# A recurrent layer and an attention layer: a clear and a normalisation moved, the last numerators on VectorE, six output buffers with odd sums on VectorE

## The diff under test

Three things. In the first layer, the numerator product of the last chunk of the last batch is issued by VectorE, ahead of the product with the reciprocal; all others stay on GpSimd. In the set-up of the second layer, GpSimd clears the value buffer after the second chunk's statistics and the first low half of xr, and ScalarE normalises the first chunk before it waits for the scales and loads one of them. In the output stage there are six result buffers in place of four (the four semaphores of the attention's stores serve the last four of them), and the adds of x1 alternate: even chunks on GpSimd, odd chunks on VectorE, with a semaphore for each engine.

```diff
--- before.py
+++ after.py
@@ -305,6 +305,7 @@
                         rstd_of(n + 3)
                     if left >= 1:
                         hidden_low(n + 1)
+                    if left >= 2:
                         numerator(n + 1)
 
                 chunks(pool, body)
@@ -694,6 +695,10 @@
                     if left >= 1:
                         gate_input(n)
 
+                    if left == 0:
+                        dve.wait_ge(num_done, n + 1 + 1)
+                        dve.wait_ge(sig_done, n + 1)
+                        nc.vector.tensor_tensor(out_num[:], out_num[:], sig_r[:], ALU.mult).then_inc(q_done, 1)
                     dve.wait_ge(q_done, n + 1 + 1)
                     dve.wait_ge(rden_done, 2 * n + 2)
 
@@ -1174,12 +1179,12 @@
                     nc.gpsimd.tensor_tensor(xr_half[:, 1], x_r[:], xr_half[:, 0], ALU.subtract).then_inc(xr_low, 1)
 
                 rstd_of(0)
+                rstd_of(1)
+                xr_low_of(0)
                 pool.memset(val[:], 0.0).then_inc(consts_set, 1)
                 pool.wait_ge(consts_set, 6)
                 for s in range(2):
                     pool.memset(val[:, s].rearrange("p g j h e -> p (g j h) e")[:, :, D_H:D_H + 1], 1.0).then_inc(consts_set, 1)
-                rstd_of(1)
-                xr_low_of(0)
 
                 def body(b, c, left):
                     n, s = count(b, c), c % 2
@@ -1221,9 +1226,6 @@
                     register = act.alloc_register(name)
                     act.load(register, source[0:1].bitcast(I32))
                     return register
-
-                act.wait_ge(bound_done, 12)
-                x_scale = load("b_x_scale", scale[:, X:X + 1])
 
                 def normalise(n, c, first=False):
 
@@ -1269,6 +1271,8 @@
                     nc.scalar.activation(xr_half[:, 0], x_r[:], ACT.Copy).then_inc(xr_high, 1)
 
                 normalise(0, 0, first=True)
+                act.wait_ge(bound_done, 12)
+                x_scale = load("b_x_scale", scale[:, X:X + 1])
                 xn_of(0, 0)
                 for w, halves, i in parts:
                     nc.scalar.activation(halves[:, 0], w, ACT.Copy, scale=scale[:, i:i + 1]).then_inc(w_high, 1)
@@ -1917,7 +1921,7 @@
             return ctx.enter_context(nc.semaphore(name))
 
         SLOTS, ROWS, X_ROWS = ahead.SLOTS, ahead.ROWS, ahead.X_ROWS
-        OUT, HALVES, SUMS = 4, 4, 4
+        OUT, HALVES, SUMS = 6, 4, 4
         LOADS = 16 * 2
         early_rows = 16 * (TPC - 1)
         w_o, gate, loaded = scales.w_o, ahead.gate, ahead.loaded
@@ -1927,12 +1931,12 @@
         prod = sb("d_prod", [P, OUT, TPC, DIM])
         ps_o = ctx.enter_context(nc.psum_tensor("d_ps_o", [P, SUMS, TPC, DIM], F32))
 
-        stored = [sem(f"d_stored{i}") for i in range(OUT)]
+        rows_stored = [sem(f"d_stored{i}") for i in range(OUT - ahead.OUTS)] + ahead.o_stored
         t_high = sem("d_t_high")
         t_low = sem("d_t_low")
         out_mm = sem("d_out_mm")
         prod_done = sem("d_prod_done")
-        sum_done = sem("d_sum_done")
+        sums_done = [sem(f"d_sum_done{i}") for i in range(2)]
 
         attn_v, x1_v, out_v = channel_view(d["attn"]), token_view(d["x1"]), token_view(out)
 
@@ -1941,6 +1945,11 @@
 
         def x1(s):
             return ahead.x1[:, s] if s < X_ROWS else more_x1[:, s - X_ROWS]
+
+        def stored(n):
+
+            s = n % OUT
+            return rows_stored[s], 16 * (n // OUT + 1) + (batch_stored(BATCH) if s >= OUT - ahead.OUTS else 0)
 
         def batch_stored(batches):
 
@@ -1958,13 +1967,13 @@
                 for s in range(ahead.OUTS):
                     sp.wait_ge(ahead.o_stored[s], batch_stored(BATCH))
                 for n in range(NCH):
-                    sp.wait_ge(sum_done, n + 1)
-                    sp.dma_start(out_v[n], prod[:, n % OUT]).then_inc(stored[n % OUT], 16)
+                    sp.wait_ge(sums_done[n % 2], n // 2 + 1)
+                    sp.dma_start(out_v[n], prod[:, n % OUT]).then_inc(rows_stored[n % OUT], 16)
                     if n + SLOTS < NCH:
                         sp.dma_start(attn(n % SLOTS), attn_v[n + SLOTS]).then_inc(loaded[n % SLOTS], 16)
                         sp.dma_start(x1(n % SLOTS), x1_v[n + SLOTS]).then_inc(loaded[n % SLOTS], 16)
-                for s in range(OUT):
-                    sp.wait_ge(stored[s], 16 * NCH // OUT)
+                for n in range(NCH - OUT, NCH):
+                    sp.wait_ge(*stored(n))
 
             @block.tensor
             def _(pe):
@@ -2006,20 +2015,19 @@
                         low(n + 2)
                     dve.wait_ge(out_mm, n + 1)
                     if n >= OUT:
-                        dve.wait_ge(stored[n % OUT], 16 * (n // OUT))
+                        dve.wait_ge(*stored(n - OUT))
                     nc.vector.scalar_tensor_tensor(prod[:, n % OUT], ps_o[:, n % SUMS], scales.out[:], gate[:, n], ALU.mult, ALU.mult).then_inc(prod_done, 1)
-                    if n == NCH - 1:
-
+                    if n % 2:
                         dve.wait_ge(prod_done, n + 1)
-                        dve.wait_ge(sum_done, n)
-                        nc.vector.tensor_tensor(prod[:, n % OUT], prod[:, n % OUT], x1(n % SLOTS), ALU.add).then_inc(sum_done, 1)
+                        dve.wait_ge(loaded[n % SLOTS], LOADS * (n // SLOTS + 1) + (early_rows if n % SLOTS < X_ROWS else 0))
+                        nc.vector.tensor_tensor(prod[:, n % OUT], prod[:, n % OUT], x1(n % SLOTS), ALU.add).then_inc(sums_done[1], 1)
 
             @block.gpsimd
             def _(pool):
-                for n in range(NCH - 1):
+                for n in range(0, NCH, 2):
                     pool.wait_ge(loaded[n % SLOTS], LOADS * (n // SLOTS + 1) + (early_rows if n % SLOTS < X_ROWS else 0))
                     pool.wait_ge(prod_done, n + 1)
-                    nc.gpsimd.tensor_tensor(prod[:, n % OUT], prod[:, n % OUT], x1(n % SLOTS), ALU.add).then_inc(sum_done, 1)
+                    nc.gpsimd.tensor_tensor(prod[:, n % OUT], prod[:, n % OUT], x1(n % SLOTS), ALU.add).then_inc(sums_done[0], 1)
 
 
 def build(nc, a, out):
```

## What the kernel has to compute

```python
xn = _layernorm(x)
s = _L0_attn_ref(xn, ...)          # time-mixed r, k, v; scan over time; sigmoid(r) * num / den; @ Wo
g = _silu(_L0_ffn_ref(xn, ...))    # relu(xn @ W1 + b1) @ W2 + b2
x = x + s * g
xn = _layernorm(x)
s = _L1_attn_ref(xn, ...)          # causal attention, 16 heads, latent q and kv, rotary part; @ W_O
g = _silu(_L1_ffn_ref(xn, ...))    # sigmoid(xr @ W_r) * (relu(xk @ W_k)**2 @ W_v)
x = x + s * g
```

## Baseline

| what | value |
|---|---|
| time, median of 3 runs | 2093.03 us (2091.72 to 2093.38) |
| time of the profiled execution | 2092.82 us |
| its span | 2091.1 us |
| its mean granted TensorE clock | 0.978 |
| TensorE matmul busy | 1914.7 us (92%) |
| VectorE busy | 1743.4 us (83%) |
| ScalarE busy | 1729.5 us (83%) |
| GpSimd busy | 595.8 us (28%) |

### Profiler output for the unedited kernel

The page is one execution under the profiler, slowest core; times in us unless marked ns, Lnnn a source line. Parts: engine busy times, 40 slices in busy tenths (PEclk is TensorE's granted clock), DMA queues, the critical chain, the costliest instruction groups (busy, mean ns, idle before and its releaser), DMA issues. The chain is left out here.

```text
span 2091.1 us, 53369 instructions
## 1 busy us (share of the span) xinstructions
PE 1914.7 (92%) x22950; PEld 984.0 (47%) x22950; DVE 1743.4 (83%) x2273; ACT 1729.5 (83%) x2121; POOL 595.8 (28%) x433
## 2 busy tenths in 40 slices
PE   3998998998997699999899999999999999999986
PEld 1555565565564355555443444443444443444435
DVE  6998998998985787787688888888888888888876
ACT  5766766766764678778799999999999999999972
POOL 1555565565564366566200000000000000000008
PEclk9999999999998799999899999999999999999999
DMA  3001001001200355557422222222222222221229
GB/s 105 21 21 36 26 21 33 30 21 32 61 21 31 112 181 179 167 191 160 155 69 70 70 73 55 68 71 67 71 72 58 67 68 51 63 61 47 66 87 325
DMA packets 130220, 166.24 MB, mean 79 GB/s; under 512 B 13632, under 2 KB 101696, under 8 KB 129728
## 3 DMA queue, kind: packets, MB, share of 16 engines
q1 hardware_dynamic: 127952, 160.59, 26.0%
q10 hardware_dynamic: 2032, 2.24, 0.3%
HBM read 91.21 MB, written 71.57 MB: 78 GB/s over the span
## 5 line engine op out<-in xcount | busy, mean ns | idle before, releaser
L1761 ACT ACTIVATE c_probs<-c_ps_b 128x1536 f32<-128x1536 f32 x544 | 892.0, 1640 | 0.0
L1875 PE MATMUL c_ps_o<-c_probs,c_v 128*32 128x256 f32 (+3 forms) x6656 | 582.2, 453 | 3.9 <-DVE c_probs L1793 0.8
L1793 DVE TENSOR_SCALAR c_probs<-c_probs 128x2048 f32<-128x2048 f32 (+2 forms) x415 | 433.7, 1055 | 68.2 <-ACT c_probs L1761 67.8
L1855 PE MATMUL c_ps_b<-c_qk 24*128 24x256 f16 (+2 forms) x8064 | 459.9, 294 | 4.5 <-PEq L1102 4.5
L1855 PE MATMUL c_ps_a<-c_qk 24*128 24x256 f16 (+2 forms) x2688 | 449.9, 294 | 6.8 <-ACT c_probs L1760 5.2
L1760 ACT ACTIVATE c_probs<-c_ps_a 128x512 f32<-128x512 f32 x544 | 422.9, 777 | 2.3 <-PE c_ps_a L1855 2.3
L1855 PEld LDWEIGHTS c_ps_b<-c_qk 24*128 24x128 f16 x8064 | 222.8, 93 | 331.2 <-ACT c_probs L1761 243.8
L2022 POOL TENSOR_TENSOR d_prod<-d_prod,d_x 128x1024 f32<-128x1024 f32 x8 | 26.2, 3292 | 1021.8 <-DVE d_prod L2010 1021.8
L1875 PEld LDWEIGHTS c_ps_o<-c_probs,c_v 128*32 128x32 f32 x6656 | 161.8, 109 | 245.7 <-issue 126.9
L276 POOL TENSOR_TENSOR a_hidh<-a_hid,a_hidh 128x512 f16<-128x512 f32 x128 | 204.2, 1625 | 192.4 <-ACT a_hidh L398 191.0
L1798 DVE TENSOR_SCALAR c_probs<-c_probs 128x1536 f32<-128x1536 f32 (+2 forms) x208 | 165.6, 803 | 55.0 <-ACT c_probs L1761 52.7
(11 more groups left out here) (269 smaller groups left out, 2804.4 us busy)
## 6 DMA issues: line engine op xcount, KB each, us to landing
v_d<-b_val SPq DMA_DIRECT2D x16, 1024.0 KB
c_v<-v_d SPq DMA_DIRECT2D x64, 256.0 KB
rows<-in_x SPq DMA_DIRECT2D x16, 512.0 KB, 4.9
x_d<-rows_out SPq DMA_DIRECT2D x16, 512.0 KB, 3.2
rows<-x_d SPq DMA_DIRECT2D x16, 512.0 KB, 5.0
qc_d<-b_qc SPq DMA_DIRECT2D x16, 512.0 KB
kc_d<-b_kc SPq DMA_DIRECT2D x16, 512.0 KB
gate_d<-rows_out SPq DMA_DIRECT2D x16, 512.0 KB, 3.3
```

The source lines that it names most:

```text
L1761: nc.scalar.activation(probs[:, t % NPROB, PARTS[1]], ps_b[:, t % 2], ACT.Exp, scale=unscale).then_inc(exp_b_done, 1)
L1793: nc.vector.tensor_scalar(tile, tile, P_MAX, P_MIN, ALU.min, ALU.max).then_inc(clip_done, 1)
L1855: mm = nc.tensor.matmul(into, k[rows, hk, kt * P:(kt + 1) * P], tokens[rows, hq], start=(i == 0), stop=(i == len(TERMS) - 1), tile_positio ...
L1875: mm = nc.tensor.matmul(ps_o[j * VW:(j + 1) * VW, column:column + w], v[:, kt, j * VW:(j + 1) * VW], probs[:, step % NPROB, j, at:at + w], ...
```

## A guess before measuring

Gains come only where TensorE waits or the last store is issued; the attention between merely shifts earlier, and transfers pace the output loads. 3.7 + 5.1 + 2.5 = 11.3 us less, predicting 2082 us, range 2078 to 2087.

## Measured

| | before | after |
|---|---|---|
| time, median | 2092.62 us (6 runs, 2091.72 to 2093.38) | 2083.72 us (6 runs, 2082.82 to 2084.15) |
| span of the profiled execution | 2091.1 us | 2082.2 us |
| TensorE matmul busy | 1914.7 us | 1913.8 us |
| VectorE busy | 1743.4 us | 1753.9 us |
| GpSimd busy | 595.8 us | 572.3 us |

A forecast was written before the change was run, and what follows sets the result against it.

The forecast's parts named there:

- 3.7 for the first layer's end: End of the first layer: with the last numerator on VectorE, TensorE starts at about 664 instead of 667.74, 3.7 us less.
- 5.1 for the set-up: Set-up of the second layer: normalisation starts at about 681.0, transposes follow near 683.1, scales ready; set-up 5.1 us earlier.
- 2.5 for the output stage: Output stage: six buffers and odd sums on VectorE send the last store near 2085, not 2087.5, 2.5 us less.
- the forecast 659.5: End of the first layer: the last numerator's product is ready on VectorE near 659.5.
- The clear was forecast to fall beside the first chunk without harm: Second layer: the moved clear falls near 701 to 705, after the first low half and before GpSimd's next sum.
- The rival of a new stall there: Second layer's first chunk: the moved clear stalls VectorE as before; part of the slower side, chance of slower 0.02.
- transfers pace the loads: Output stage: transfers set the pace of the loads; the last chunk's conversion starts at 2075.47 with its arrival.
- I expect no change there: Output stage: the last chunk's arrival and conversion, at 2075.47, are expected not to change.
- the 9.5 us from the last conversion to the last store: Output tail: conversion at 2075.47, then low half, two odd sums, three products, GpSimd's chunk 14 sum; last store near 2085.
- The forecast's strongest rival: Clear stalls VectorE; odd sums stretch it beyond the transfers' pace, some 1.5 us in each of 16 chunks; slower 0.02.
- Its 2098 us: Time the forecast gave for its strongest way to the slower side; chance of slower 0.02.

## Afterwards

### Why the prediction was right in direction and size, and where its steps missed

The forecast was 11.3 us less from three terms, 3.7 for the first layer's end, 5.1 for the set-up, 2.5 for the output stage; 8.9 was measured. The first two terms are the whole result, and the third brought nothing. With the output part taken out, the kernel still took 2084.42 us against 2093.33 before.

- **The main cause** is that two stretches in which TensorE waited got shorter. At the end of the first layer VectorE computes the last numerator instead of GpSimd, which was busy with eight low halves: alone this saved 3.9 us. In the set-up of the second layer, GpSimd's 3.51 us clear no longer holds VectorE's scales, and ScalarE normalises while they are computed. The way from the last store of the first layer to the first product of the second fell from 24.76 to 19.39 us. With only the clear moved it was 21.81, with only the normalisation moved 20.66.
- **First layer: the term was right, its path was not.** I had TensorE start 3.7 us earlier. It started 2.57 us earlier. The first of VectorE's two products was ready at 659.72, close to the forecast 659.5, but the second, for which the forecast leaves about 1.3 us, took 2.06 beside GpSimd's low halves, where it had taken 1.22 before. TensorE then won 2.5 us that I had not counted, since after a short idle time its 24 matmuls ran at full clock (2.79 us, before 5.30). And of the 5.1 us that it was done earlier, GpSimd's gate, which became the last wait, let 3.77 through. That the sum came to 3.77 is luck.
- **Set-up: right**, 5.37 against 5.1 us. The clear was forecast to fall beside the first chunk without harm, and it did: VectorE's operation beside it reads PSUM and took 1.43 us, with the clear and without. The rival of a new stall there did not come about. By the Trainium skill, "SBUF — State Buffer", section "Who interferes with whom", VectorE and GpSimd share one pair of SBUF ports, which the one that issues first then holds for its whole instruction, and a tensor_scalar can take that pair in VectorE's 2-port modes. The trace agrees: 3.05 us beside the clear, 0.17 us without it.
- **Output stage: the last load.** The first step that failed here is "transfers pace the loads" with "I expect no change there". The last load was converted 50.72 us into the stage, before 49.37, 1.35 us later. The stage's first sum had been multiplied 1.04 us later, at a granted clock of 0.54 where it had been 0.74, and the first store and the loads behind it were issued later too. Over eight kernels the last load follows that first sum: where the sum came after 6.97 to 7.18 us the last load was converted after 49.26 to 49.89, where it came after 7.94 to 8.20, after 49.95 to 50.88. The highest of these belongs to a kernel with only the clear moved, whose output stage is that of before. With twelve unneeded matmuls put ahead of the changed kernel's first sum it came 0.83 us and the last load 0.9 us earlier. How much of the 1.35 us is due to the first sum, and how much to VectorE's odd adds, is not shown: with the output part taken out and the first sum at 7.94 us, the last load was converted after 49.95.
- **Output stage: the chain behind the last load.** The second step that failed is the 9.5 us from the last conversion to the last store. I added up a conversion, VectorE's work and one GpSimd sum, and left TensorE out. TensorE's 2.79 us at full clock would not have upset the sum: in the kernel before the last product ended 8.01 us after the conversion, and an add of 1.22 behind it gives 9.2. In the changed kernel that product ended after 9.01 us and the add after 10.68. The low half took 2.37 us (of it 1.1 waiting for GpSimd's add), TensorE 4.17 at a granted clock of 0.65, after 1.97 us idle, and the add 1.63. With the adds back on GpSimd and six buffers kept, the low half took 1.29 us and TensorE ran at full clock. The tail still shrank by 1.1 us, not by 2.5, and the later load took that back.
- **The slow side.** The forecast's strongest rival had the odd adds stretch VectorE beyond the pace of the loads by 1.5 us in each of 16 chunks. Its 2098 us doesn't follow from that: 16 times 1.5 is 24 us, on top of about 2084 from the first two terms. Nor did it come about. An odd add took up to 2.07 us beside GpSimd's (1.22 without), and VectorE worked a pair of chunks in 6.88 us, while the loads of a pair took 8.1 us in both kernels.
- **What stays open.** The tail gain is clear: from the last conversion to the end it is 14.14 to 14.61 us in the three kernels with six buffers and 15.60 to 15.75 in the five with four. What the whole output part is worth is less so. The stage as it was before lasted 64.9 to 66.6 us over those five kernels, and beside a nearly equal first sum the changed stage was 0.45 us shorter (65.25 against 65.7). One trace each can't settle whether the odd adds on VectorE cost anything in the loads.

### What to carry to other kernels

Where all engines start a stage together, look for a long clear or fill on GpSimd beside tiny VectorE operations: its cost shows on VectorE's row (3.05 us for nine columns), not on GpSimd's, and often it can simply run later. Let an engine do what needs no scales before it waits for them. A chain behind the last transfer has to be added up over all engines on it, with the lengths the rows show when the neighbour is busy, and a changed owner of one step asks who will be waited for next (here the gate on GpSimd).

### What was not expected of the hardware

- **The low clock at a stage's start costs a different amount in each kernel, mostly with the same code.** From the output stage's first transfer to the first multiplied sum it took 6.97 us before, 6.98 with only the numerator moved, 7.01 with only the normalisation, but 8.20 with only the clear moved, 7.94 with the output part taken out and 8.01 with the whole change. The first twelve products of the second layer took 4.03 to 5.28 us over the eight kernels. Such differences of 1.2 us are half of what the output part was meant to bring. By the Trainium skill, "TensorE: Matmul & The Clock Gate", section "What's actually happening", the throttled state is the default and activity releases it. The rows agree as far as they go: after 7.3 us in which TensorE was idle, the granted clock is 0.50 (1.2 GHz) over the first 3 us of the output stage, and from 11 us on it is 1.00 (2.4 GHz).
- **A VectorE low half waits until a GpSimd add has ended.** The last low half started at 2068.76 beside an add that ran from 2067.70 to 2070.05, and ended at 2071.13: 1.08 us after the add, near the 1.27 us that it takes alone. In the kernel before, where VectorE's low half began first (2069.93, GpSimd's add at 2070.16), it took 1.27 us and the add 3.26 in place of 2.35. By the Trainium skill, "SBUF — State Buffer", section "Who interferes with whom", a VectorE instruction with two inputs from SBUF contends with a GpSimd instruction that reads SBUF; these rows agree.
